# Flamingo block with 32 experts: four sets of spare rows, zero fills counted by the add semaphores, and 26 unread matmuls ahead of the first expert tile

**Profiler page.** The page is one execution under the profiler, slowest core; times in us unless marked ns, Lnnn a source line. Parts: engine busy times, 40 slices in busy tenths (PEclk is TensorE's granted clock), DMA queues, the critical chain, the costliest instruction groups (busy, mean ns, idle before and its releaser), DMA issues.

```text
span 827.6 us, 24613 instructions
## 1 busy us (share of the span) xinstructions
PE 727.4 (88%) x5313; PEld 460.8 (56%) x5407; DVE 561.4 (68%) x1909; ACT 418.0 (51%) x983; POOL 527.6 (64%) x454
## 2 busy tenths in 40 slices
PE   5699999953559889999999999999999999999991
PEld 4456566642436556566655666566666666666650
DVE  8568888888947457666766666656676676666650
ACT  3567777743634345445545544544454454445430
POOL 1568888870033576677666676777677666677762
PEclk9899999975769999999999999999999999999996
DMA  6713322320046798999899989999989998998873
GB/s 218 211 59 105 117 102 93 117 93 27 1 145 145 171 224 202 245 227 216 197 239 237 207 206 201 231 218 244 208 207 251 226 218 198 218 247 160 151 143 50
DMA packets 84705, 144.34 MB, mean 174 GB/s; under 512 B 8864, under 2 KB 41632, under 8 KB 84672
## 3 DMA queue, kind: packets, MB, share of 16 engines
q0 software_dynamic: 38272, 97.20, 53.7%
q1 hardware_dynamic: 46400, 46.76, 17.7%
HBM read 94.32 MB, written 49.61 MB: 174 GB/s over the span
## 4 chain that ended last, share of the span: by engine, by line
PE 52%; issue 5%; DMA 5%; ACT 2%; DVE 1%; DVEq 1%; ACTq 1%; POOL 0%; POOLq 0%
PE bank L657 28%; PE bank L763 6%; PE bank L795 4%; PE bank L799 3%; PE bank L798 3%; PE bank L796 3%; DMA out_rows<-cstage,s_i 3%; PE bank L784 2%; DMA xg<-table,g_i 2%; PE bank L794 2%; ACT wsp L559 2%; DVEq L318 1%; DVE guT L1148 0%; DVE wsp L1125 0%; ACTq L559 0%
## 5 line engine op out<-in xcount | busy, mean ns | idle before, releaser
L468 POOL DMA_INDIRECT out_rows<-cstage,s_i x148 | 240.9, 1627 | 136.5 <-ACT s_i L567 52.1
L657 PE MATMUL bank<-wsp,xT 128*128 x1776 | 315.2, 328 | 6.3 <-issue 6.2
L657 PEld LDWEIGHTS bank<-wsp,xT 128*128 128x128 f16 x1776 | 168.5, 98 | 104.6 <-issue 10.1
L455 POOL DMA_INDIRECT xg<-table,g_i x152 | 152.3, 1002 | 100.2 <-DVE g_i L1118 43.4
L1159 DVE SCALAR_TENSOR_TENSOR th<-sil,gw,bank 128x192 f32<-128x192 f32 x148 | 61.2, 413 | 187.8 <-ACT sil L574 181.1
L574 ACT ACTIVATE sil<-bank 128x192 f32<-128x192 f32 x148 | 48.4, 327 | 158.2 <-PE bank L657 152.1
L579 ACT ACTIVATE guhl<-th 128x192 bf16<-128x192 f32 x148 | 53.6, 362 | 109.9 <-DVE th L1159 109.9
L1132 DVE COPY xT<-bank 128x1024 f16<-128x1024 f16 x150 | 102.5, 684 | 9.2 <-PE bank L763 9.2
L566 ACT ACTIVATE cstage<-bank 128x512 f32<-128x512 f32 x148 | 87.2, 589 | 34.5 <-PE bank L799 34.3
L763 PE MATMUL bank<-id_h,xg 128*128 128x128 f16 x1200 | 93.2, 221 | 12.5 <-DMA xg<-table,g_i 12.5
L1125 DVE TENSOR_TENSOR wsp<-wst,wsp (+1 forms) x160 | 99.1, 685 | 0.1
(11 more groups left out here) (216 smaller groups left out, 992.5 us busy)
## 6 DMA issues: line engine op xcount, KB each, us to landing
wst<-in_L_ffn_w SPq DMA_DIRECT2D x32, 384.0 KB
wst<-in_L_ffn_v SPq DMA_DIRECT2D x32, 384.0 KB
wst<-in_L_ffn_w SPq DMA_DIRECT2D x32, 256.0 KB
wst<-in_L_ffn_w SPq DMA_DIRECT2D x64, 128.0 KB
cstage<-in_ctx SPq DMA_DIRECT2D x4, 1024.0 KB, 6.7
xg<-table,g_i POOLq DMA_INDIRECT x152
out_rows<-cstage,s_i POOLq DMA_INDIRECT x148
xg<-in_x,x_from POOLq DMA_INDIRECT x22, 3.8
```

The source lines that it names most:

```text
L455: pool.indirect_dma_start(hrow_w[:, r], None, table, bass.IndirectOffsetOnAxis(ap=g_i[:, r:r + 1], axis=0))\
L468: pool.indirect_dma_start(out, bass.IndirectOffsetOnAxis(ap=s_i[:, r:r + 1], axis=0), ysb[:, r], None, compute_op=ALU.add).then_inc(s_add[ ...
L657: mm_ = pe.matmul(dst, lhs[:, (part * KD + k) * P:(part * KD + k + 1) * P], weights(w, k), start=first and k == 0 and (part, w) == (0, 0), ...
```

**Timings so far.**

- time, median of 3 runs: 830.15 us (829.02 to 834.67)
- profiled execution: time, span: 829.35 us, 827.6 us
- TensorE matmul busy: 727.4 us (88%)
- VectorE, ScalarE, GpSimd busy: 561.4, 418.0, 527.6 us
- mean granted clock of TensorE: 0.95
- HBM read, written: 94.32 MB, 49.61 MB
- indirect adds (L468): 148, mean 1627 ns on GpSimd
- gathers of expert tiles (L455): 152, mean 1002 ns on GpSimd
- chain that ended last, by engine: PE 52%, issue 5%, DMA 5%, ACT 2%

**Computes.**

```python
def _layernorm(x, axis=-1, eps=1e-05):
    m = jnp.mean(x, axis=axis, keepdims=True)
    v = jnp.var(x, axis=axis, keepdims=True)
    return (x - m) / jnp.sqrt(v + eps)
...
        def _moe(x, wg, w1, v1, w2):
            T = x.shape[0]
            logits = x @ wg.T
            scores = jax.nn.softmax(logits, axis=-1)
            weights, idx = jax.lax.top_k(scores, K)
            weights = weights / jnp.sum(weights, axis=-1, keepdims=True)
            flat_e = idx.reshape(-1)
            flat_t = jnp.repeat(jnp.arange(T), K)
            flat_w = weights.reshape(-1)
            order = jnp.argsort(flat_e)
            e_s = flat_e[order]
            t_s = flat_t[order]
            w_s = flat_w[order]
            group_sizes = jnp.bincount(e_s, length=E).astype(jnp.int32)
            xs = x[t_s]
            g = jax.lax.ragged_dot(xs, w1, group_sizes)
            u = jax.lax.ragged_dot(xs, v1, group_sizes)
            h = jax.nn.silu(g) * u
            ys = jax.lax.ragged_dot(h, w2, group_sizes)
            out = jnp.zeros((T, x.shape[1]), x.dtype).at[t_s].add(ys * w_s[:, None])
            return out
...
    x = x + jnp.tanh(g_xattn[0]) * _L0_xattn_ref(_layernorm(x, axis=-1), itok_BxS_13_99985, ctx_2048, ctx_2048, ctx_2048)
    x = x + jnp.tanh(g_ffn[0]) * _L0_ffn_ref(_layernorm(x, axis=-1), L0_ffn_wg, L0_ffn_w1, L0_ffn_v1, L0_ffn_w2)
```

**Patch.** The spare rows go from one set of 128 to four: column n of a list points its unfilled places to set n mod 4, so that four tiles in a row have spare rows of their own. Tiles behind the last real one are no longer flagged. The zero fill of the spare rows of `out` is issued by GpSimd in four parts, each counted on one of the four add semaphores, so that all later waits on these are 16 higher; this also lets the first four adds wait by their flags, where before they waited for all adds ahead of them. The fill of the spare rows of `table` becomes four transfers. TensorE gets 18 unread 128x512 matmuls behind the sort and 8 more between the transposes of tiles 0 and 1.

```diff
--- before.py
+++ after.py
@@ -42,7 +42,7 @@
 RUN = 4
 M_PEEL = 12
 IOTA = max(ML, P)
-NR = T + P
+NR = T + 4 * P
 ROW = 2 * D + 2 * E
 GU = 2 * F
 WEXP = KD * GU + 2 * D
@@ -100,7 +100,8 @@
         iota_h = sb("iota_h", [P, IOTA], FP16)
         part_i = sb("part_i", [P, 1], I32)
         part_f = sb("part_f", [P, 1])
-        spare_row = sb("spare_row", [P, 1])
+        spare_i = sb("spare_i", [P, ML], I32)
+        spare = sb("spare", [P, ML])
         own_id = sb("own_id", [P, TP])
         own_i = sb("own_i", [P, TP], I32)
         id_f = sb("id_f", [P, P])
@@ -345,8 +346,9 @@
                     sp.dma_start(wg_sb[:, :], wg).then_inc(s_wgin, 16)

                     sp.wait_ge(s_zero, 1)
-                    sp.dma_start(table[T:NR, :], zero_row[:, :]).then_inc(s_zeroed, 16)
-                    sp.dma_start(out[T:NR], zero_row[:, 0:D].bitcast(F32)).then_inc(s_zeroed, 16)
+                    for r in range(4):
+                        rows = slice(T + r * P, T + (r + 1) * P)
+                        sp.dma_start(table[rows, :], zero_row[:, :]).then_inc(s_zeroed, 16)

             def weights(e, stage):
                 st13 = wst[:, stage, 0:KD * GU].rearrange("p (k n) -> p k n", k=KD)
@@ -375,7 +377,13 @@
             pool.iota(iota_i[:, :], [[1, IOTA]], base=0, channel_multiplier=0).then_inc(s_iota, 1)
             pool.iota(part_i[:, :], [[1, 1]], base=0, channel_multiplier=1).then_inc(s_iota, 1)
             pool.iota(own_i[:, :], [[1, TP]], base=1, channel_multiplier=TP).then_inc(s_iota, 1)
+
+            pool.iota(spare_i[:, :], [[0, ML // 4], [P, 4]], base=T + 1, channel_multiplier=1).then_inc(s_iota, 1)
             pool.memset(zero_row[:, :], 0).then_inc(s_zero, 1)
+
+            pool.wait_ge(s_zero, 1)
+            for r in range(4):
+                pool.dma_start(out[T + r * P:T + (r + 1) * P], zero_row[:, 0:D].bitcast(F32)).then_inc(s_add[r], 16)
             def rstd(t, looped):

                 if looped or in_x(t.plus(2)):
@@ -436,7 +444,7 @@

             pool.wait_ge(s_xready, 1)

-            pool.wait_ge(s_zeroed, 32)
+            pool.wait_ge(s_zeroed, 64)
             for t in range(-4, XT + 5):
                 step(At(None, t), X_PEEL <= t < X_PEEL + X_LOOP * X_RING)

@@ -460,16 +468,17 @@
                 r = t.mod(4)
                 for back in (3, 2, 1):
                     v = t.plus(-back)
-                    if t.i is not None or v.n >= 4:
-                        pool.wait_ge(s_add[v.mod(4)], (v.uses(4) + (1 if back == 3 else wait)) * 16)
-                    elif v.n >= 0:
-                        pool.wait_ge(s_add[v.n], 16)
+                    if t.i is not None or v.n >= 0:
+                        pool.wait_ge(s_add[v.mod(4)], (v.uses(4) + 1 + (1 if back == 3 else wait)) * 16)
                 hold(pool, s_si, t.plus(1).n)
                 pool.indirect_dma_start(out, bass.IndirectOffsetOnAxis(ap=s_i[:, r:r + 1], axis=0), ysb[:, r], None,
                                         compute_op=ALU.add).then_inc(s_add[r], 16)

             for t in range(4):
                 gather_h(At(None, t))
+
+            for r in range(4):
+                pool.wait_ge(s_add[r], 16)

             def m_step(t, word, k):
                 gather_h(t.plus(4))
@@ -481,7 +490,7 @@
             for back in (3, 2, 1):
                 add_rows(end.plus(-back), field(word, 3 - back))
             for r in range(4):
-                hold(pool, s_add[r], end.plus(r).uses(4) * 16)
+                hold(pool, s_add[r], end.plus(r).uses(4) * 16 + 16)

                 hold(pool, s_hrow[r], end.plus(r + 4).uses(4) * 16)

@@ -562,7 +571,7 @@
                 act.wait_ge(s_md, t.plus(1).n)

                 if t.i is not None or t.n >= 4:
-                    act.wait_ge(s_add[t.mod(4)], t.uses(4) * 16)
+                    act.wait_ge(s_add[t.mod(4)], t.uses(4) * 16 + 16)
                 act.activation(ysb[:, t.mod(4)], py[t.mod(2)][:, :], ACT.Copy).then_inc(s_y, 1)
                 act.activation(s_i[:, t.mod(4):t.mod(4) + 1], m_row[:, dyn(t.n, 1)], ACT.Copy).then_inc(s_si, 1)

@@ -807,9 +816,16 @@
                     transpose_hid(t.plus(-1))


+            def keep_busy(n):
+
+                for _ in range(n):
+                    pe.matmul(bank[4][:, :], id_b[:, :], wsp[:, 0, 0, 0:D], start=True, stop=True)
+
+            keep_busy(18)
             pe.wait_ge(s_mready, 1)
             pe.wait_ge(s_eready, 1)
             transpose_h(At(None, 0))
+            keep_busy(8)
             transpose_h(At(None, 1))
             end = m_rounds(pe, m_step, t_words[:, 3])
             word = pe.value_load(t_words[0:1, 3, dyn(end.i + end.c // 4, 1)], min_val=0, max_val=2 ** 30 - 1)
@@ -829,7 +845,7 @@
                 dve.wait_ge(sem_, done[0])


-            dve.wait_ge(s_iota, 3)
+            dve.wait_ge(s_iota, 4)
             s = s_xs
             dve.memset(ones[:, :], 1.0)
             dve.memset(power[:, :], -0.5)
@@ -840,7 +856,7 @@
             dve.tensor_copy(own_id[:, :], own_i[:, :])
             dve.tensor_copy(part_f[:, :], part_i[:, :])
             alone(s, dve.tensor_copy(iota_f[:, :], iota_i[:, :]))
-            dve.tensor_scalar(spare_row[:, :], part_f[:, :], float(T + 1), None, ALU.add)
+            dve.tensor_copy(spare[:, :], spare_i[:, :])
             for m, op in ((id_f, ALU.is_equal), (id_h, ALU.is_equal), (id_b, ALU.is_equal), (before, ALU.is_gt)):
                 ins = dve.tensor_scalar(m[:, :], iota_f[:, 0:P], part_f[:, 0:1], None, op)
             ins.then_inc(s_const, 1)
@@ -919,7 +935,7 @@

             def unfilled(s, ids, fix, rows, n):

-                alone(s, dve.tensor_scalar(fix[:, :], ids[:, :], 0.5, spare_row[:, 0:1], ALU.is_lt, ALU.mult))
+                alone(s, dve.scalar_tensor_tensor(fix[:, :], ids[:, :], 0.5, spare[:, 0:n], ALU.is_lt, ALU.mult))
                 return dve.scalar_tensor_tensor(rows[:, :], ids[:, :], -1.0, fix[:, :], ALU.add, ALU.add)

             alone(s, unfilled(s, x_list, x_fix, x_to, XL))
@@ -1076,7 +1092,7 @@

                 dve.memset(t_src[:, 2, 0:3], 0.0)
                 dve.wait_ge(s_eclash, 1)
-                dve.scalar_tensor_tensor(t_src[:, 2, 3:ML], iota_f[0:1, 0:ML - 3], tiles, py[0][0:1, 0:ML - 3], ALU.is_ge, ALU.max)
+                dve.tensor_copy(t_src[:, 2, 3:ML], py[0][0:1, 0:ML - 3])

                 alone(s, dve.scalar_tensor_tensor(t_flag[:, :], t_exp[0:1, :], E - 1.5, t_first[:, :], ALU.is_lt, ALU.mult))
                 alone(s, dve.scalar_tensor_tensor(t_src[:, 1], t_exp[0:1, :], 1.0, t_flag[:, :], ALU.add, ALU.mult))

```

**Outcome.** The kernel now needs 1.5% less time.

The changed kernel took 816.95 us (median of 4 runs, 815.58 to 819.88) against 831.19 us (829.02 to 834.67) for the kernel before on the same chip: a ratio of 0.985, with a 95% interval from 0.9826 to 0.9874 (the plain quotient of the two medians is 0.983). The profiled execution took 815.58 us with a span of 813.8 us, where the one before had 829.35 us and 827.6 us.

The account below looks back on a forecast made before the run. TensorE was taken to bound the expert tiles, with other limits at both ends of that stage. 830.2 - 3 - 4.5 - 7 + 2.5 = 818, plus 1 us kept for transfers: 819 us, range 812 to 826.

Parts of the forecast that it names:

- The first adds: Start of the expert stage: only flagged adds wait, so TensorE's 3.04 us gather wait and most low clock after it go: 4.5 us.
- The tail: End of the kernel: the last two adds, taken for filler tiles, lose their flags and follow about 1.9 us apart: 7 us.
- The unread matmuls: Gap behind the sort: they keep TensorE's clock up, 1.9 us from the first tile, about 1.5 us from transposes; 3 us counted.
- The 1.5 us that were added for faster transposes: Start of the expert stage: three groups of transposes run at the higher clock, about 1.5 us saved.
- What follows tile 16: Expert tiles after the early gains: TensorE bounds them, so both gains at the stage's start should reach the end.
- The 1 us that it kept back: Allowance on the whole sum for gains given back to transfers: 1 us, from 818 to 819 us.
- The front: Kernel start, while contexts load: 1.6 MB more zeros and wider index work make it 2.5 us later.
- the price of the zeros: Context loading: 1.6 MB is about 5 us of the transfer engines' time, some in gaps, with engines 0.92 busy.
- The forecast's worst case, 836 us: Fills delay contexts 5 us, low clock holds transposes back 2 us, early gains lost, last adds still wait; slower had chance 0.04.

**Why the prediction was right, and which terms were off.**

The forecast was 819 us with a range from 812 to 826 us, faster. Measured were 816.95 us against 831.19 us. The time fell because GpSimd's adds no longer wait where they need not: at the start of the expert stage (7.6 us of the 13.8 us between the profiled spans) and at its end (6.5 us). The full clock for the first tile (2.0 us) and a longer front (2.2 us) cancel each other.

**The first adds: right in mechanism, too small.** The forecast was that adds 1 to 4 no longer wait for every add ahead of them, that the gathers behind them come in time, and that a wait of TensorE of 3.04 us and the low clock behind it go: 4.5 us. The stretch from the first matmuls of tile 3 to those of tile 16 became 7.56 us shorter. With those waits put back alone the kernel took 824.5 us, and this stretch was 6.9 us longer than in the changed kernel; the other 0.6 us are traced to no part. The step that failed is the size: it counted one late gather, but before there were two more at 299 and 304 us (waits of 1.16 and 0.81 us). The one cost 4.8 us with the low clock behind it (the tile took 8.43 us and not 3.64 us), near the forecast; the two others cost 1.4 and 1.0 us. The early adds start 5.7 to 7.0 us apart while a tile takes 3.64 us, and GpSimd needs until about 304 us to catch up. Two lines of before show the same stream late and then without a pause. Timeline of GpSimd before:

```profile
274.92 1.57 POOL L468 DMA_INDIRECT out_rows<-cstage,s_i  x1 [3.82 <-issue]
...
299.99 1.59 POOL L468 DMA_INDIRECT out_rows<-cstage,s_i  x1 [0.30 <-issue]
```

**The tail: right, half a microsecond too large.** The forecast took the last two adds for those of tiles behind the last real one, waiting only because of their flags (a flagged add waits for the two adds just ahead of it too), and gave 7 us. The end became 6.45 us shorter, and with the flags put back alone it was 6.3 us longer again (822.7 us). The adds now follow 2.58 and 2.20 us apart, not 1.9 us: they start 0.80 us behind the moment when ScalarE has written their row numbers, and it does so for the last tiles 2.6 and 2.2 us apart.

**The unread matmuls: right in mechanism, 1 us too large.** The forecast was that they keep the clock up and save 3 us. They save 2.0 us: without them the stretch from the end of the sort to tile 3 takes 22.51 us, with them 20.50 us, and the time without them was 820.3 us. The first tile's twelve up matmuls, the first ones that use the expert's weights, give 1.9 us of that (4.02 us to 2.12 us). The 1.5 us that were added for faster transposes are what failed: they gave about 0.1 us. Up to the first up matmuls nothing was gained, for these start 10.17 us behind the end of the sort with the unread matmuls and without. The transposes of tile 0 stand ahead of a wait for tile 1's rows. Those of tile 1 began 8.5 us behind the sort in both kernels, when the rows had landed, and the up matmuls begin 1.71 us behind that start at either clock. Those of tile 2 did take 0.61 us and not 1.06 us, but ahead of tile 3 TensorE then waited longer for a copy of VectorE (1.54 us against 1.19 us). The 18 matmuls behind the sort did nothing by themselves: with the 8 between the transposes left out, TensorE idled 2.58 us there, the clock fell from 1.00 to 0.50 after 243 us, the up matmuls took 4.02 us, and the kernel took 817.8 us with a stretch to tile 3 of 22.85 us. The Trainium skill, TensorE: Matmul & The Clock Gate, section Why this matters for your kernels, says that too long an idle stretch between bursts of matmuls brings the clock back to its lower level. The traces agree: the clock stayed at 1.00 where the second gap was filled but for 0.54 us, and went to 0.50 where it was left at 2.58 us. Whether the 8 would have done without the 18 is not shown.

**What follows tile 16: right.** The forecast was that TensorE bounds the expert tiles and hands early gains to the end. From tile 16 to tile 147 the two kernels took 492.80 and 492.84 us. The 1 us that it kept back for gains lost to transfers was not needed.

**The front: the size about right, the cause wrong in the main.** The forecast was 2.5 us, mostly for 1.6 MB of zeros that delay the contexts. The front became 2.2 us longer. The step that failed is the price of the zeros. It was read from the load of the transfers at 15 to 20 us, but much of the zeros went from 10 to 15 us, where there was room (229 GB/s before, 411 GB/s after). And taking three quarters of the fills away did not bring the front back: the sort ended at 235.4 us, later than the changed kernel's 233.9 us. Nor did letting the first gathers go ahead of the fills (233.7 us).

What the runs show in its place is the new index work first (a wider pattern of row numbers, which GpSimd makes and VectorE waits for at its start), and then TensorE's clock. The first twelve matmuls that use the contexts, before and in the changed kernel (timelines of TensorE; the record of the first of the twelve is missing in the row of before):

```profile
29.47 3.82 PE L657 MATMUL bank<-CT,xT 128*128 x11 [1.71 <-ACT xT L527]
```

```profile
31.97 4.32 PE L666 MATMUL bank<-CT,xT 128*128 x12 [2.33 <-issue]
```

By the rows they start 2.5 us later, and an estimated 2.9 us later with the missing record, which would stand one matmul of 0.43 us ahead. With the index work alone added to the kernel before, which starts VectorE 0.55 us later and puts the last context 1.6 us later, they start at 31.86 us; in the changed kernel with a quarter of the fills, at 31.93 us. So the index work alone is enough for the delay up to there, and the fills add nothing to it. Behind that point the clock decides: the twelve took 2.76 us with the index work alone (granted clock 1.00 from 32 to 34 us) and 5.30 us with a quarter of the fills (0.50), and the sort ended at 232.7 us and at 235.4 us, against 231.7 us in the kernel before.

The terms do not add up to a sum. When the index work was taken away from VectorE's start in the changed kernel, the last context came sooner, but the first gathered rows landed later, VectorE waited for them until 25.45 us, and the sort ended 2.0 us later still (235.9 us). Why the rows landed later there, and why the clock is up in one kernel and down in another at 32 us, stays open. The sort's end also differs by 0.8 us between kernels with the same front, so the 2.2 us is known no better than that.

The forecast's worst case, 836 us, adds up to about 837 us by its own terms (5 us for the contexts and 2 us for the transposes on top of 830.2 us, with no gain left).

**What to carry to other kernels.**

When one in-order stream issues both the loads of later tiles and the stores of earlier ones, a wait at a store is paid by the loads behind it, and it goes on being paid until the stream has caught up: count every late load until then, not the first alone. Look at the first and last few tiles of a loop by themselves, where waits are often stronger than the data needs; here tiles 3 to 15 and the last three adds gave 14 us, in a stage where the 131 tiles from tile 16 to tile 147 did not move. When an idle gap of TensorE is filled to keep its clock up, look at every gap up to the work that is to run fast: 18 matmuls ahead of the first gap gave nothing while the second was left at 2.58 us. And count only the work that nothing else holds back: here the up matmuls gained 1.9 us and the transposes ahead of them nothing.

**What the runs showed of the hardware.**

Removing transfers at the start made the start longer: with a quarter of the fills the second sort ended at 235.4 us and not at 233.9 us. The first matmuls with the contexts started at the same time (31.93 and 31.97 us), but TensorE's clock was at half from 25 us until behind them, and the twelve took 5.30 us and not 4.32 us.

One indirect add lands 4.62 to 4.77 us behind its start on GpSimd at the tail, where little else is moving, although GpSimd is busy with it for 1.55 us. So two adds that wait for each other stand about 5.6 us apart, and unflagged ones follow as fast as their row numbers come (2.6 and 2.2 us). Where a wait and a landing fall together by chance, the profile can name the wrong one: the last two adds of the changed kernel are put down to a transfer that they do not wait for.
